# Eight 512-column keep-warm matmuls among the key-value products of the RWKV-6 state

### What does this kernel compute?

```python
def step(h, xs):
    qi, ki, vi, wi = xs
    kv = ki[..., :, None] * vi[..., None, :]
    oi = jnp.einsum('bhk,bhkv->bhv', qi, h + u[None, :, :, None] * kv)
    h = h * jnp.exp(wi)[..., None] + kv
    return (h, oi)
# 4 heads, keys of 128, values of 32; then
mu = o.mean(-1, keepdims=True)
var = ((o - mu) ** 2).mean(-1, keepdims=True)
o = (o - mu) * jax.lax.rsqrt(var + EPS) * gn_w + gn_b
o = o * (g * jax.nn.sigmoid(g))
return o @ o_W.T
```

### What does the change do?

In `key_value_products` one keep-warm matmul (128 x 128 weights, 512 columns, both from x) is issued ahead of chunks 0 and 2 in each of the two halves: four for each sequence, eight in all. They write the PSUM bank that the scores of the same sequence later start anew. No wait and no semaphore is changed.

```diff
                     if half:
                         pe.wait_ge(kv_mm[u], 1)
                     for t in range(T):
+                        if t % 2 == 0:
+                            keep_warm(nc, bank[u][O_BANK], x[:, 0:N], 1)
                         for pair in range(H // 2):
                             for n in range(NSQ):
                                 j = pair + H // 2 * ((n + half) % 2)
```

### What does the profiler show before the change?

The page is one execution under the profiler, slowest core; times in us unless marked ns, Lnnn a source line. Parts: engine busy times, 40 slices in busy tenths (PEclk is TensorE's granted clock), DMA queues, the critical chain, the costliest instruction groups (busy, mean ns, idle before and its releaser), DMA issues. The chain is left out here.

```text
span 289.3 us, 5600 instructions; the slowest of 8 cores (281.2 to 289.3 us)
## 1 busy us (share of the span) xinstructions
PE 252.5 (87%) x2227; PEld 188.4 (65%) x2227; DVE 187.8 (65%) x321; ACT 119.7 (41%) x268; POOL 79.3 (27%) x90
## 2 busy tenths in 40 slices
PE   7898899599999979986895798899999998889385
PEld 2343495589999979954521565788779972745363
DVE  0597469339579758800157889897983337679992
ACT  2463253124434243320464698229237024725341
POOL 3000000748686866540001289420000000000400
PEclk9999958699999999997999799999999669999789
DMA  6999305111111111015000000000000000000011
GB/s 158 323 314 325 106 1 147 46 36 36 39 49 37 48 36 45 31 37 138 1 0 0 0 2 0 2 2 5 2 3 2 2 2 0 3 0 0 0 39 36
DMA packets 8906, 14.86 MB, mean 51 GB/s; under 512 B 1456, under 2 KB 6544, under 8 KB 8880
## 3 DMA queue, kind: packets, MB, share of 16 engines
q1 hardware_dynamic: 6352, 10.95, 12.9%
q0 software_dynamic: 1472, 3.02, 3.5%
q10 hardware_dynamic: 1056, 0.52, 0.7%
HBM read 11.93 MB, written 2.56 MB: 50 GB/s over the span
## 5 line engine op out<-in xcount | busy, mean ns | idle before, releaser
L612 POOL DMA_INDIRECT moe_picked<-moe_rows_dram,moe_token x23 | 25.5, 1110 | 53.3 <-DVE moe_token L702 47.3
L626 POOL DMA_INDIRECT moe_back_dram<-moe_y_rows,moe_dest x23 | 27.0, 1174 | 18.4 <-ACT moe_y_rows L886 14.4
L743 DVE TENSOR_TENSOR moe_h<-moe_b,moe_silu 128x512 f32<-128x512 f32 x23 | 15.7, 682 | 22.1 <-ACT moe_silu L880 9.2
L804 PE MATMUL moe_b<-moe_picked_t,moe_staged 128*128 128x128 f32 x184 | 26.4, 286 | 2.3 <-issue 2.3
L1187 PEld LDWEIGHTS l1a_quad<-l1a_q_pair,l1a_k_pair 128*64 128x64 f32 x768 | 23.3, 138 | 5.8 <-issue 2.7
L804 PEld LDWEIGHTS moe_b<-moe_picked_t,moe_staged 128*128 128x128 f32 x184 | 24.1, 202 | 2.8 <-issue 2.4
L812 PE MATMUL moe_b<-moe_picked_t,moe_staged 128*128 128x128 f32 x184 | 25.2, 281 | 0.0
L822 PE MATMUL moe_y<-moe_staged_down,moe_h 128*128 128x128 f32 x184 | 24.3, 275 | 0.5 <-issue 0.4
L1187 PE MATMUL l1a_quad<-l1a_q_pair,l1a_k_pair 128*64 128x32 f32 (+1 forms) x768 | 24.2, 223 | 0.0
L1737 POOL TENSOR_TENSOR ffn_h<-ffn_v,ffn_scale 128x704 f32<-128x704 f32 x2 | 3.4, 1675 | 75.1 <-DVE ffn_v L201 75.1
L812 PEld LDWEIGHTS moe_b<-moe_picked_t,moe_staged 128*128 128x128 f32 x184 | 23.2, 198 | 0.0
(11 more groups left out here) (276 smaller groups left out, 523.8 us busy)
## 6 DMA issues: line engine op xcount, KB each, us to landing
moe_weights<-in_moe_weights SPq DMA_DIRECT2D x8, 768.0 KB, 14.6
l_wide<-in_l_wide SPq DMA_DIRECT2D x1, 856.5 KB, 18.3
x<-in_x SPq DMA_DIRECT2D x2, 256.0 KB, 4.1
moe_rows_dram<-moe_rows SPq DMA_DIRECT2D x2, 256.0 KB, 3.3
moe_back<-moe_back_dram SPq DMA_DIRECT2D x2, 256.0 KB, 4.7
moe_back<-moe_back_dram ACTq DMA_DIRECT2D x2, 256.0 KB, 6.7
out_x<-x SPq DMA_DIRECT2D x4, 128.0 KB, 2.0
moe_picked<-moe_rows_dram,moe_token POOLq DMA_INDIRECT x23
```

Source lines behind the costliest of these rows:

```text
L612: pool.indirect_dma_start(out=picked[:, b, :], out_offset=None, in_=rows_dram, in_offset=bass.IndirectOffsetOnAxis(ap=token[:, b:b + 1], a ...
L626: pool.indirect_dma_start(out=back_dram, out_offset=bass.IndirectOffsetOnAxis(ap=dest[:, b:b + 1], axis=0), in_=y_rows[:, b, :], in_offset ...
L743: TT(h[:, b % DEEP, :], b3[b % 2][:], silu[:, b % 2, :], ALU.mult).then_inc(h_ready, 1)
L804: last = mm(b1[q % 2][:, c * P:(c + 1) * P], staged[:, q % DEEP, SILU_W + c * P:SILU_W + (c + 1) * P], picked_t[:, q % DEEP, :], start=Tru ...
```

### How fast was the old version?

| | us |
|---|---|
| time, median of 3 runs | 291.56 (291.13 to 294.08) |
| profiled execution, its time | 291.18 |
| its span, slowest core (core 5) | 289.3 |
| spans of cores 0 to 3 | 281.2 to 283.3 |
| spans of cores 4 to 7 | 287.6 to 289.3 |
| PE busy | 252.5 (87%) |
| DVE busy | 187.8 (65%) |
| ACT busy | 119.7 (41%) |

### Did it help?

The edit cost 1.4% of the run time.

| | before | after |
|---|---|---|
| time, median, us | 291.89 (291.13 to 294.08, 4 runs) | 296.12 (295.2 to 298.36, 4 runs) |
| ratio | | 1.0135, 95% interval 1.0079 to 1.019 |
| profiled execution: its time, us | 291.18 | 296.38 |
| its span, slowest core, us | 289.3 (core 5) | 294.6 (core 1) |

The kernel became slower, by 1.35%. The ratio leaves out executions in which one die of the chip ran longer at a lower clock, and the medians don't, which is why it isn't their quotient. From the page after the change: the span, the busy time of TensorE, and the granted clock in 40 slices.

A forecast was written before the change was run, and what follows sets the result against it. TensorE's chain of key-value products, scores and state products was taken to set the pace. Eight keep-warms add 6.9 us and the held clock gives back 3.9, so 3.0 us later: 294.6 us, range 291.7 to 297.6.

The forecast's parts named there:

- account of path and clock: Key-value stretch: eight keep-warms add 6.9 us to TensorE's chain, and the clock they hold gives back 3.9 us.
- the added matmuls are on the path: Key-value products: TensorE is the chain and VectorE waits, so all eight matmuls, four ahead of each scan, add time.
- one costs 0.86 us: Each keep-warm of 512 fp32 columns is two records 0.43 us apart, so 0.86 us, and eight cost 6.9 us.
- the clock would hold: Key-value stretch: dense columns should hold the granted clock, which on core 5 had fallen to 0.50.
- 1 to 3 us at risk: Light stretch behind the second set: 1 to 3 us worse if the clock still falls there.
- holding it gives back 3.9 us: Key-value stretch on core 5, with the shorter low stretch: 3.9 us come back from the clock.
- The sum: End of the last state products: 6.9 us added, 3.9 given back, so 239.9 instead of 236.9 us, 3.0 later.
- The last state products: Behind the second scan: 1.54 us before, some 0.8 at full clock, 0.9 in the forecast's sum.
- What follows the stage: Work behind the last state products: ran at full clock by and large and just moves back.
- The way to faster: Slowest core's clock usually falls earlier: as much as 10 us back for 6.9 spent, about 288.5 us; over 1% faster: 0.07.

### Why was the prediction right, and which term was too small?

Forecast was a kernel about 1% slower, 294.6 us in a range of 291.7 to 297.6; it took 296.12, 1.35% slower. The account of path and clock held; the price of one keep-warm was too small.

The main cause of the outcome: eight keep-warm matmuls put 8.9 us of TensorE work into a stage where TensorE alone sets the pace, and the clock that they hold up gives back 3.8 us on cores whose clock had been at half for about 10 us there and 6.8 us on those where that had been 17 us. The stage, from the first transpose to the first matmul of the feed-forward, took 29.0 to 29.2 us on six cores and 32.1 on two before, and 34.2 on all eight after. With two matmuls at each place, where no clock was left to win, it took 7.0 us more on one core and up to 7.5 on others: the bare price of eight more. With 256 columns instead of 512 it took 30.75 us on the one core that held its clock and 38.9 on the four where the clock fell in the first set, in the same execution: the price of the clock.

- That the added matmuls are on the path: right. VectorE's wait for the first set of products, those of sequence 0, grew from 5.2 to 9.6 us.
- That one costs 0.86 us: too small, and the step that missed. It was taken from keep-warm matmuls that follow one another; 1.1 us was measured among the key-value products. The columns do cost 0.43 us for 256 (with 256 columns a stage at full clock was 3.4 us shorter), and a second keep-warm behind the first costs 0.86. The other 0.25 us is at the borders between keep-warm and products. The products before and after alternate between partitions 0 to 63 and 64 to 127, and run in pairs, one weight load every 0.11 us for each half; a matmul over all 128 partitions breaks this, and PEld stands idle for 0.76 us ahead of the next product. With keep-warms on 64 partitions alone, one keep-warm and the eight products behind it took 1.77 us instead of 2.03 to 2.07. The Trainium skill, page "TensorE: Matmul & The Clock Gate", section "Step-by-step: what each phase is for", says that a weight load is pulled ahead of running matmuls when the row groups don't conflict, or when it goes to the background weight buffer. The traces agree with the first: beside a keep-warm on 64 partitions the load and the first products on the other 64 started within 0.01 us of it; with 128 partitions they started 0.53 us after its second record, about when that ended. That it is the load, and not the product itself, that has to wait was not shown apart.
- That the clock would hold: right. The granted clock was 1.00 in the stretch on all eight cores, also in the light work behind the second set, where the prediction had 1 to 3 us at risk.
- That holding it gives back 3.9 us on cores like the slowest, with the shorter low stretch: right, 3.8 (29.0 less 25.3, the stage at full clock without keep-warms). 25.3 is not measured directly, but three kernels agree on it within 0.2: 34.2 less 8.9; 30.75 less 5.4 with 256 columns; 29.9 less 4.4 with keep-warms in the second set alone, on a core that held its clock.
- The sum was 3.0 us later; on cores like the slowest it was 5.1, of which 2.0 is the term above. The last state products, put at 0.8 to 0.9 us at full clock, took 1.1. What follows the stage moved back unchanged, as forecast: 43.0 to 43.2 us before, 42.9 to 43.1 after on seven cores. The kernel's median moved by 4.2 us. That lies between the 2.1 and the 5.1 us of the two kinds of core, and which core comes last changes between executions, through work ahead of this stage; how much each adds to the 4.2 was not taken apart. That the median moved less than the 5.1 us brought it nearer to the forecast, and the prediction had not worked that out.
- The way to faster, that the slowest core's clock usually falls early and 10 us come back: did not come. The most that came back on a core was 6.8 us.

### To carry to other kernels

A keep-warm matmul on the path must be paid with clock that it saves in its own neighbourhood: work out the stage at full clock, take it from the stage as it is (here 3.8 us, or 6.8), and put no more matmul time in than that. Making them smaller is not a safe way out, as half as many columns cost 3.4 us less on the one core where the clock held, about as much or 1.3 us less on three where it fell late, and 4.7 us more on the four where it fell in the first set. Price a filler by the neighbours that it interrupts, not by a run of its own kind.

### What did the runs show of the hardware that was not expected?

- The clock fell while TensorE showed as busy: 5.93 of 6 us with 128-column keep-warms, as the clock went to half. The Trainium skill, page "TensorE: Matmul & The Clock Gate", section "What's actually happening", has a block that sets the clock by how busy TensorE has been recently. Here the busy time of the matmul records did not tell whether it would fall: they showed 5.93 of 6 us with 512-column keep-warms too, and there the clock stood at 1.00.
- Keep-warms at the same eight places fared differently, in one profiled execution each: 512 columns on 128 partitions held the clock on all eight cores, 512 on 64 partitions on none, 256 on 128 partitions on one, 128 on 128 partitions on none.
- A smaller filler could be worse than none. The stage took 35.5 to 35.7 us with 128 columns and 42.3 to 42.5 with 64 rows, against 29.0 to 32.1 with none. Before the change the low stretch here took about 10 us on six cores and 17 on two; with 128 columns 17 us on cores 4 to 7, with 256 columns 20 us on the same four, with 64 rows 24 on all, and with keep-warms in the second set alone 20 to 24 on six cores. Once the clock was at half, four dense matmuls of 2 us each in 16 us did not raise it; on one of these cores it came back among the dense matmuls of the normalisation behind the stretch. That the filler's work at half clock makes the stretch itself longer is part of it; whether it is all of it stays open.
- Two cores with the same program, at the same moment in the stage, differed: one kept its clock and one lost it. What decided between them the traces don't show.
